# A two-layer graph network: the first node stage with gating one group later and x in eight buffers

### What does this kernel compute?

```python
x = _layernorm(x + _L0_gnn_ref(x, node_vec1, src, dst, edge_attr_4, edge_attr_64, ...), axis=-1)
x = _layernorm(x + _L1_gnn_ref(x, node_vec1, edge_attr_16, edge_attr_4, src, dst, ...), axis=-1)
```

```python
sc_s = s @ sc_ws * a * _inv(S_IN)
sc_v = jnp.einsum('nci,cd->ndi', v, sc_wv) * a[:, :, None] * _inv(V_IN)
...
pre_s = sc_s + o_s
pre_v = sc_v + o_v
scalars = jax.nn.silu(pre_s[:, :64])
gates = jax.nn.sigmoid(pre_s[:, 64:96])
gated = gates[:, :, None] * pre_v
```

### What does the change do?

In the first node stage, VectorE calls `gated0` and `residual0` with a lag of 3 turns instead of 2, and `stats_of` with a lag of 4 instead of 3. TensorE calls `turn_back` with a lag of 2 instead of 1. The turned x has eight buffers instead of four and eight semaphores of its own, and its load waits for the turning back of seven groups earlier instead of three. The load of x1 in the second edge stage, which shared the four semaphores, has four of its own.

```diff
-        xzT = four("xzT", [P, GROUP + P])
+        xzT = eight("xzT", [P, GROUP + P])
...
-        s_nxT = sem4("turned_x_loaded")
+        s_nxT = [sem(f"turned_x_loaded{u}") for u in range(RING)]
...
+        s_x1 = sem4("x1_loaded")
...
-                                 x1_rows[bass.ds(m * GROUP, GROUP), :].rearrange("(p t) c -> p (t c)", t=T)).then_inc(s_nxT[v], 32)
+                                 x1_rows[bass.ds(m * GROUP, GROUP), :].rearrange("(p t) c -> p (t c)", t=T)).then_inc(s_x1[v], 32)
...
-                    wait_count(sp, s_xb, g - 3)
-                    sp.dma_start(xzT[u][:, :], A["xzT"][bass.ds(m, 1)].rearrange("a k n -> k (a n)")).then_inc(s_nxT[u], 32)
+                    wait_count(sp, s_xb, g - 7)
+                    sp.dma_start(xzT[u][:, :], A["xzT"][bass.ds(m, 1)].rearrange("a k n -> k (a n)")).then_inc(s_nxT[u], 16)
...
-                    pe.wait_ge(s_nxT[v], landed(g, v, 4, 32))
+                    pe.wait_ge(s_x1[v], landed(g, first_of(v, 4), 4, 32))
...
-                    pe.wait_ge(s_nxT[u], landed(g, u % 4, 4, 32))
+                    pe.wait_ge(s_nxT[u], landed(g, u, RING))
...
-                    run_stages(pe, 0, NG, 10, [(0, nodes0), (1, turn_back)], RING)
+                    run_stages(pe, 0, NG, 10, [(0, nodes0), (2, turn_back)], RING)
...
-                    act.wait_ge(s_nxT[v], landed(g, v, 4, 32))
+                    act.wait_ge(s_x1[v], landed(g, first_of(v, 4), 4, 32))
...
-                    run_stages(dve, 0, NG, 10, [(2, gated0), (0, add_table), (2, residual0), (3, stats_of)], RING)
+                    run_stages(dve, 0, NG, 10, [(3, gated0), (0, add_table), (3, residual0), (4, stats_of)], RING)
```

### What does the profiler show before the change?

One profiled execution on the slowest core, in us unless ns is written; L12 is line 12 of the kernel. 1 busy time (PEld: TensorE's weight loads), 2 busy tenths in 40 slices (PEclk: granted clock), 3 DMA queues, 4 the chain that ended last, 5 costly groups with the idle time before them and its releaser, 6 DMA issues.

```text
span 2163.6 us, 47406 instructions
## 1 busy us (share of the span) xinstructions
PE 1455.3 (67%) x10400; PEld 1296.5 (60%) x10400; DVE 1433.2 (66%) x5629; ACT 1085.8 (50%) x3628; POOL 1501.5 (69%) x2021
## 2 busy tenths in 40 slices
PE   3088888888888667776773899999999999000000
PEld 2077777777777556665662788888888898000000
DVE  4078777777777367777774566666666666188887
ACT  1044444444444247777776455555555554066666
POOL 3068788887787556666666477777777777377776
PEclk7599999999999889989886899999999999555555
DMA  9956666666666578878775477777777776599997
GB/s 388 422 108 135 134 138 138 136 133 134 138 137 134 113 215 261 259 248 268 253 253 180 124 172 171 174 170 173 173 169 174 169 175 148 128 344 374 350 356 263
DMA packets 253878, 439.88 MB, mean 203 GB/s; under 512 B 33424, under 2 KB 131152, under 8 KB 250576
## 3 DMA queue, kind: packets, MB, share of 16 engines
q1 hardware_dynamic: 150288, 306.88, 43.4%
q0 software_dynamic: 75264, 67.79, 22.8%
q10 hardware_dynamic: 28224, 64.24, 7.6%
HBM read 235.50 MB, written 203.27 MB: 203 GB/s over the span
## 4 chain that ended last, share of the span: by engine, by line
POOL 28%; PE 23%; issue 21%; DMA 10%; DVE 7%; ACT 5%; SPq 4%; ACTq 1%; POOLq 1%; another core or an unknown queue 0%; DVEq 0%
POOL table L468 9%; POOL xg L451 6%; DMA tab<-table 5%; POOL half_rstd L502 4%; PE ps L628 3%; DMA table<-sums,row_all 3%; SPq L357 3%; DVE res L1012 3%; PE ps L647 2%; DVE tab L978 2%; PE ps L611 2%; PE ps L595 2%; PE ps L609 2%; DVE stats L1021 2%; PE ps L559 2%
## 5 line engine op out<-in xcount | busy, mean ns | idle before, releaser
L468 POOL DMA_INDIRECT table<-sums,row_all x392 | 630.2, 1608 | 306.5 <-ACT sums L762 135.4
L810 ACT ACTIVATE y<-res,norm 128x160 f32<-128x160 f32 x784 | 343.5, 508 | 157.6 <-POOL norm L504 99.8
L747 ACT COPY msg<-ps 128x192 f32<-128x192 f32 (+1 forms) x196 | 57.6, 294 | 610.7 <-PE ps L628 568.6
L957 DVE SCALAR_TENSOR_TENSOR x1g<-ps,a_all,x1g 128x160 f32<-128x160 f32 x392 | 132.5, 379 | 199.2 <-PE ps L648 143.8
L451 POOL DMA_INDIRECT xg<-x_rows,src_all x196 | 196.8, 1004 | 68.7 <-issue 58.8
L451 POOL DMA_INDIRECT xg<-in_x_rows,src_all x196 | 201.7, 1029 | 59.6 <-issue 59.0
L1021 DVE BATCH_NORM_STATS2 stats<-res 128x6 f32<-128x160 f32 x784 | 195.5, 311 | 4.6
L912 DVE TENSOR_TENSOR pe<-ps,ea_all 128x192 f32<-128x192 f32 x196 | 69.6, 355 | 161.6 <-ACT msg L747 93.4
L502 POOL TENSOR_TENSOR half_rstd<-var,minus_half 128x8 f32<-128x8 f32 x98 | 164.4, 1678 | 14.2
L609 PE MATMUL ps<-weights,midT 128*128 128x128 f32 (+1 forms) x784 | 161.4, 289 | 12.0 <-DVE msg L917 9.8
L679 PE MATMUL ps<-weights,xzT 128*128 128x160 f32 x784 | 156.1, 349 | 16.9 <-DVE tab L978 16.9
(11 more groups left out here) (114 smaller groups left out, 4657.7 us busy)
## 6 DMA issues: line engine op xcount, KB each, us to landing
tab<-table SPq DMA_DIRECT2D x98, 384.0 KB, 4.2
table<-zeros SPq DMA_DIRECT2D x24, 1536.0 KB
table<-zeros SPq DMA_DIRECT2D x98, 324.0 KB
tab<-table SPq DMA_DIRECT2D x98, 324.0 KB, 5.0
xzT<-in_xzT SPq DMA_DIRECT2D x98, 320.0 KB
x_rows<-y ACTq DMA_DIRECT2D x98, 320.0 KB, 2.9
x1g<-x_rows SPq DMA_DIRECT2D x98, 320.0 KB
base_rows<-x1g SPq DMA_DIRECT2D x98, 320.0 KB
```

Of the source, the lines that this page charges most:

```text
L468: pool.indirect_dma_start(out=table[l], out_offset=bass.IndirectOffsetOnAxis(ap=row_all[:, at:at + 1], axis=0), in_=sums[j % 4][:, t, 0:W] ...
L810: last = nc.scalar.activation(y[u][:, t, :], res[u][:, t, :], ACT.Identity, scale=rstd[u][:, t:t + 1], bias=shift[u][:, t:t + 1])
L957: last = stt(x1g[v][:, 2 * b + t, :], n1_ps[:, t, :], a, x1g[v][:, 2 * b + t, :], ALU.mult, ALU.add)
```

### How long did it take before?

| | |
|---|---|
| time, median of 3 runs | 2178.64 us (2171.26 to 2224.41) |
| the profiled execution: time, span | 2165.54 us, 2163.6 us |
| busy over the span: PE, DVE, ACT, POOL | 67%, 66%, 50%, 69% |
| chain that ended last: POOL, PE, issue, DMA, DVE, ACT | 28%, 23%, 21%, 10%, 7%, 5% |
| mean transfer rate | 203 GB/s |
| granted clock, mean | 0.855 |

### What was predicted before the run?

The prediction took VectorE and GpSimd, releasing each other in turn, to hold the first node stage at 8.14 us a pair. At 7.0 us, 1.14 us x 49 = 56 us go: 2178.6 - 56 = 2123 us, range 2092 to 2153 us.

### Faster or slower?

Run time went down by 3.4%.

The changed kernel takes 2102.51 us as the median of 10 runs (2097.21 to 2149.28), against 2174.63 us for the kernel before in 10 runs (2170.72 to 2224.41). The ratio is 0.9664 with a 95% interval of 0.9649 to 0.9679: 3.4% faster, 72 us. The profiled execution took 2104.77 us with a span of 2102.6 us. Single executions of most kernels here, the unchanged one too, are some 30 to 60 us longer than the rest; in the two of them that were traced the excess lies in the second edge stage (755 and 735 us instead of 696), and the ratios leave such executions out.

The account below looks back on a forecast made before the run.

Parts of the forecast that it names:

- The main cause: First node stage: VectorE's table sum stands behind gating that waits for GpSimd, which waits for that sum; 8.14 us a pair.
- That eight buffers are part of it: First node stage: eight buffers let x come seven groups ahead; no time of its own was given.
- The second lag: First node stage, TensorE: with the turn of x one group later, TensorE meets the same residual as before; no size given.
- the pair of 7.0 us: First node stage: two groups after the change, down from 8.14 us, since five nearly full engines won't mesh without gaps.
- GpSimd's own work of 6.41 us: First node stage: GpSimd's work remaining in a pair without its 1.73 us wait; if all that wait went, 85 us saved.
- ScalarE's 6.83 us: First node stage: ScalarE's work remaining in a pair without its 1.31 us wait, taken as impossible to remove.
- their 6.43 us a pair: First node stage: DMA engines busy 0.79 of 8.14 us, taken as work that can't be removed.
- the 6.14 us: First node stage: VectorE's work remaining in a pair without its 2.00 us wait.
- The way to a slower kernel that was named: TensorE's granted clock drops from 0.88 to 0.50 under the denser rhythm; kernel about 2282 us; slower by over 2%: chance 0.05.
- The slower kernel that was priced: First node stage at clock 0.50: TensorE's 71.8 us in 100 become 126 us, the pair 10.3 us, the kernel about 2282 us.

### Why was the prediction right?

Forecast were 2123 us in a range of 2092 to 2153 us, and a kernel faster by over 2% as the likeliest outcome. Measured were 2102.5 us, 3.4% faster. The mechanism was right; the size of the gain was forecast at 56 us and measured at 72 us.

The main cause, that VectorE's table sum stood behind a gating that waited for GpSimd, while GpSimd waited for the table sum, was named and holds. In the trace of before, GpSimd idled 1.73 us in each pair of groups waiting for the sum, and VectorE 2.00 us waiting for the gates; after the change, the first wait is gone and the second is 0.45 us. The pair went from 8.14 to 6.58 us and the first node stage from 410.1 to 338.0 us, which is the whole gain. Putting the table sum ahead of the gating on VectorE, with nothing else changed in the kernel before, took GpSimd's wait for the sum from 1.73 to 0.11 us a pair and brought the stage to 346.9 us and the kernel to 0.970 of its time.

The wording was loose in one place. The prediction said that the table sum would no longer stand behind the gating. In the changed kernel it still does, in VectorE's order; what has gone is most of the gating's wait, since its gates are now a turn older.

That eight buffers are part of it, as the prediction took for granted without a price, was right, and more than it said. With eight buffers alone the kernel took 1.0025 of the time before, with the lags alone 0.9971: neither part alone gains anything that the intervals can tell from nothing, though with the lags alone the traced stage was 13 us shorter. There VectorE waited 1.64 us a pair for the table rows, whose load queues behind that of x. The second lag, that of the turning back, was read rightly as keeping TensorE at the same residual: with it left at one group, the kernel took 1.080 of the time before.

The term that was mis-sized is the pair of 7.0 us after the change, an allowance of 0.59 us over GpSimd's own work of 6.41 us, on the ground that five nearly full engines won't mesh without gaps. They meshed: after the change GpSimd waited for no other engine, and the pair measured 6.58 us. The 0.17 us above the 6.41 us are GpSimd's own operations: by their mean times, those on the gates took 0.34 us a pair more, the power 0.04 us more and the small ones of the variance 0.20 us less. 49 pairs at 1.56 us less are 76 us, and the stage as a whole is 72 us shorter; the pair is read to about 0.1 us, 5 us of the stage. Two readings behind the allowance were too high. ScalarE's 6.83 us of "remaining work" was the pair less one wait only; it still held 0.41 us of issue gaps before the normalisation and other short idle times, and the measured pair lies below it. And the DMA engines, 79% busy before at 256 GB/s, went to 95% at 318 GB/s without a wait of VectorE for the table rows; their 6.43 us a pair were no fixed work either, since with the power left out they were busy 0.98 of 6.1 us, 5.98 us. That GpSimd's own work sets the pair after the change was confirmed by a kernel in which its power, 1702 ns, gave way to a product of 202 ns: the pair fell to 6.1 us, and then VectorE was busy all of the time, close to the 6.14 us that the rows of before gave for it.

The way to a slower kernel that was named, TensorE's clock falling to the lower level under the denser rhythm, didn't come: the clock went the other way. From 800 to 1050 us the mean granted clock rose from 0.90 to 0.98, and one of the 160-column products took 318 ns in the mean instead of 349. That isn't the cause of the gain. In the trace of before, two pairs took 16.08 us at a mean clock of 0.68 and 16.09 us at 0.99, and in that of after 13.44 us at 0.87 and at 1.00. TensorE had idle time waiting for VectorE's residual before (2.3 us a pair) as after (1.4 us). The slower kernel that was priced, 10.3 us a pair at the lower level, came only where the round went through TensorE: with the turning back one group behind, the pair took 11.6 us at a mean clock of 0.62.

### What carries over to other kernels?

When two engines appear in the list of waits as each other's releasers, once per turn and with similar totals, look for a piece of work that stands in an in-order queue behind a wait it doesn't depend on. An engine's own work in the turn, the period less its idle time, is then about where the gain ends; here the engine with no wait left came to 6.58 us against 6.41 us read beforehand. It is to be taken after all idle times, not after one wait only, and a busy share of the DMA engines is not such a work: 6.43 us a pair shrank to 5.98 us.

A lag in such a pipeline is not free where it holds a buffer longer: the load that refills the buffer moves, and with it every load behind it in the same queue. Here the lags and the buffers gave 3.4% together and nothing that the intervals can tell from none when either stood alone, and with the lag of TensorE's turning back left as it was, the kernel became 8% slower than before the change.

### What did the runs show of the hardware?

**VectorE and GpSimd slow each other where they overlap.** The first scaling of the gates on GpSimd (128 x 128 elements) took 401 ns in the mean before the change and 521 ns after it; from 800 to 1050 us of the changed kernel:

```profile
L534 POOL TENSOR_TENSOR gate<-gate,half_a 128x128 f32<-128x128 f32 x76 | 39.6, 521 | 0.0
L525 POOL TENSOR_TENSOR gate<-tab,half_a 128x128 f32<-128x128 f32 x76 | 34.1, 449 | 1.2 <-issue 0.2
L537 POOL TENSOR_TENSOR gate<-gate,half_a 128x128 f32<-128x128 f32 x75 | 30.0, 400 | 13.4 <-POOL gate L534 13.4
```

In order of time, one overlap:

```profile
1004.66 0.74 DVE L985 TENSOR_TENSOR res<-tab,gate 128x384 f32<-128x384 f32 x1 [0.25 <-POOL gate L537]
1004.94 0.72 POOL L534 TENSOR_TENSOR gate<-gate,half_a 128x128 f32<-128x128 f32 x1
```

The gating on VectorE, 0.55 us when alone, took 0.74 us, and the scaling on GpSimd, 0.40 us when alone, 0.72 us. The page "GPSIMD Engine Reference" of the Trainium skill, section "Key points", says that GpSimd shares its SBUF interfaces with VectorE and contends with VectorE's instructions that read two SBUF inputs; the gating is one, and the trace agrees. Before the change, VectorE was waiting for GpSimd just then and the two couldn't collide. Per pair, the three gate operations of the two groups took 0.34 us more on GpSimd after the change. Such overlaps were there before too, with other operations: the two short ones that took 350 and 294 ns in the mean before the change (the squared and the summed statistics) took 203 and 220 ns after it; one of them stands in the trace of before at 1016.32 us with 0.39 us, beside a gating of 0.63 us. The net is some 0.17 us a pair, a little of what the change gained.

**The granted clock follows the rhythm, and a round through TensorE amplifies it.** TensorE's mean clock from 800 to 1050 us was 0.89 to 0.90 with pairs of 8.1 to 8.2 us, 0.92 with 7.7 us, 0.97 with 6.76 us, 0.98 with 6.58 us, 1.00 with 6.1 us, and 0.62 with 11.6 us, where TensorE waited 1.8 us (86.5 / 48) for the residual in every group. In that last kernel the slower matmuls were themselves part of the round that made TensorE wait: 2.37 us for eight products that elsewhere take 1.35 us, and four groups took 25.12 us at a clock of 0.51 and 20.00 us at 0.84. Before and after the change, where TensorE isn't what the round waits for, two stretches of four groups took the same time to 0.01 us at clocks of 0.68 and 0.99, and of 0.87 and 1.00.
